# A two-layer graph kernel on one core: lots by batches, clears in pieces, a last lot on two queues, early output blocks within the groups

## The chip, the cores and the metric

The kernel runs on one core of one Trainium2 chip. The metric is the device time of one execution in microseconds. The core has TensorE (PE in the rows: matmuls, transposes), VectorE (DVE), ScalarE (ACT), GpSimd (POOL) and SyncE (SP, which only issues DMAs here). ScalarE and GpSimd also issue DMAs on queues of their own, and only GpSimd issues indirect ones.

## The reference, cut to what matters

There are 3125 nodes with 128 features and 53125 edges sorted by dst. In plain NumPy terms:

```python
h = maximum(layernorm(x), 0)
side = segment_sum(edge_weight[:, None] * h[src], dst)   # written by _spmm(vals, rows=src, cols=dst): rows gathered by dst, summed by src
x = x + (h + 3 * side) / 4
h = maximum(layernorm(x), 0)
m = h[src] + edge_attr_128
ex = exp(m - segment_max(m, dst)[dst])
agg = segment_sum(m * ex / segment_sum(ex, dst)[dst], dst)
x = x + relu(agg @ mlp_w.T + mlp_b) * scale + h
```

In the first layer `_spmm` gathers `h[dst]` and sums by `src`; in the second, `h[src]` is gathered and everything is reduced by `dst`.

## The kernel before, in words

Nodes stand in 25 blocks of 125; blocks go in 7 chunks of 4 (`CHUNKS`, the last has one block) and, at the end, in 9 chunks of 3 (`OUTS`). Edges stand in 104 groups of 512 (4 lanes of 128). `m` holds the edge features of 8 groups.

**Scatter stage.** Step n of 104 takes one group (in the order `ORDER`): TensorE makes its messages from a window of 64 rows of `h` (L1014), ScalarE weighs them (L770) into one of 8 slots `msg`, and GpSimd scatters the 512 rows with four indirect DMAs (L676) into `sorted_table` in DRAM, sorted by the block of `src`. `sorted_table` is divided into 7 lots (`LOTS`: classes of 8 groups, partitions, rows for each partition, least count). Since a lot's room is larger than what it gets, its spare places are cleared beforehand by one DMA for each lot, issued by ScalarE from `zeros` (`clear_lot`, in steps 2, 8, 12, 16, 20, 24; the first one before the first normalisation). Once all groups of a lot have landed, SyncE reads it back in units (`load_unit`, L515; 97 units, ring of 6), VectorE compares the node column (`pick_unit`, L1273), TensorE multiplies (`sum_unit`, L963), and VectorE adds each chunk into `xs` (`add_side`, L1286). `SPANS` says at which steps the units of a lot are summed; each engine works in program order, so a step can stand behind a unit that hasn't arrived. The last lot's 7 units come after all steps; there every second unit is compared on GpSimd (L687).

**Second normalisation.** For each chunk: statistics on VectorE (L1188, L1191), square root on ScalarE, scale and shift on VectorE, rows on ScalarE (`normalize`, L725), and SyncE writes them to `h2_table`. When all are written, GpSimd starts the second stage.

**Edge stage.** GpSimd gathers four lanes for each group (L697, 4 landing slots). VectorE adds them to the edge features (L1445), TensorE transposes (L1075) into one of two banks `ps_mt`, ScalarE copies them out (L793), VectorE scans forwards and backwards for the maxima (L1418, L1422), TensorE forms the exponents (L1051, L1053), ScalarE takes them (L837, L840) and makes the comparison matrix `oh` (L800 four times, L806), VectorE multiplies (L1429), TensorE sums (L1065) and VectorE adds into the accumulators (L1437). The steps overlap as a software pipeline (`pipeline`), each engine with its lag.

**End.** Output chunks 0 to 5 (`EARLY`) are complete 20 groups before the end. Within the last 16 groups and the drain they get their logarithm and exponential (L852, L856), their aggregate (L1452 to L1459, odd t from 3), their matrix product (L1084) and their relu (L847). Their multiplication by `scale` (`scale_back`, L1094), last addition (`finish`, L1467) and stores (L578, two DMAs for each chunk) come after the last group, ahead of the same work for chunks 6 to 8.

## Time and profile before

| | |
|---|---|
| runs shown | 1167.26, 1172.07, 1172.00 us, median 1172.0 |
| the profiled execution | 1171.4 us, its span 1169.6 us |
| TensorE, weight loads | 948.1 us (81%), 785.7 us (67%) |
| GpSimd | 832.9 us (71%) |
| VectorE, ScalarE | 732.6 us (63%), 569.0 us (49%) |
| mean DMA | 126 GB/s |
| first scatter, last scatter | 30.3, 564.4 us |
| first gather, last gather | 606.9, 1130.6 us |

The span has four stretches: a head until the first scatter, the scatter stage, a middle in which the last lot is read and normalised, the edge stage with its end. No engine is busy over the whole of it, so the shares don't name the bound; it is read stretch by stretch.

### The profile page before, as it was taken

How to read it: one execution, taken by the hardware profiler on the slowest of the kernel's cores; microseconds unless marked ns; L12 is line 12 of the kernel's file. 1: busy time of each engine (PE TensorE's matmuls, PEld its weight loads, DVE VectorE, ACT ScalarE, POOL GpSimd, SP SyncE). 2: the span in 40 equal slices, each digit the busy share in tenths (PEclk: the TensorE clock that was granted, in tenths of full speed). 3: DMA queues.
4: the chain of work that ended last, by engine and by line, in shares of the span. 5: the costliest groups of instructions: out<-in, count | busy, mean ns of one | idle time of the engine just before them, and what ended most of it. 6: DMA issues, size and time to landing. Idle time of an engine off the chain costs nothing.

```text
span 1169.6 us, 19640 instructions
## 1 busy us (share of the span) xinstructions
PE 948.1 (81%) x5407; PEld 785.7 (67%) x5407; DVE 732.6 (63%) x1150; ACT 569.0 (49%) x1764; POOL 832.9 (71%) x907
## 2 busy tenths in 40 slices
PE   3995699999999999997336878778787788787886
PEld 2764577787888888887335666666666666665665
DVE  8433355544553454676266888788777778778984
ACT  3331123322222222231045777777777777778774
POOL 6777567777777777777447777777777777777750
PEclk9999675766665567898777999999999999999988
DMA  6797855643444355674222433333333333333312
GB/s 198 173 208 200 217 122 144 185 122 99 132 124 121 103 151 168 186 211 157 100 89 80 109 105 107 104 99 105 108 105 108 103 99 105 108 106 97 96 45 57
DMA packets 91254, 147.83 MB, mean 126 GB/s; under 512 B 19240, under 2 KB 46904, under 8 KB 91186
## 3 DMA queue, kind: packets, MB, share of 16 engines
q1 hardware_dynamic: 57810, 73.84, 22.7%
q0 software_dynamic: 26848, 55.60, 16.1%
q10 hardware_dynamic: 6528, 17.60, 7.0%
q8 instruction: 29, 0.48, 0.2%
q14 instruction: 39, 0.32, 0.1%
HBM read 97.12 MB, written 49.84 MB: 126 GB/s over the span
## 4 chain that ended last, share of the span: by engine, by line
POOL 36%; PE 35%; issue 14%; DMA 7%; DVE 4%; ACT 2%; SPq 1%; ACTq 0%; DVEq 0%; POOLq 0%
POOL msg L697 33%; PE ps_sum L963 15%; PE ps_b L1014 11%; DMA ring<-sorted_table 6%; PE ps_cap L934 3%; PE ps_mt L970 3%; POOL sorted_table L676 3%; DVE bank L1295 1%; POOL bank L687 1%; PE ps_sum L960 1%; PE ps_cap L914 1%; DMA sorted_table<-msg,place_t 1%; PE ps_sum L1065 1%; DVE stats L1188 0%; DVE bank L1273 0%
## 5 line engine op out<-in xcount | busy, mean ns | idle before, releaser
L676 POOL DMA_INDIRECT sorted_table<-msg,place_t x416 | 398.5, 958 | 143.5 <-issue 122.9
L697 POOL DMA_INDIRECT msg<-h_table,rows x416 | 398.3, 957 | 138.7 <-issue 125.8
L770 ACT ACTIVATE msg<-ps_b,w_t 128x128 f32<-128x128 f32 x416 | 118.6, 368 | 373.8 <-PE ps_b L1014 369.9
L1065 PEld LDWEIGHTS ps_sum<-bank 128*128 128x128 f32 x1664 | 209.5, 198 | 59.0 <-issue 53.6
L963 PE MATMUL ps_sum<-ring,bank 120*125 120x128 f32 (+2 forms) x1200 | 214.1, 348 | 32.0 <-DVE bank L1273 18.2
L963 PEld LDWEIGHTS ps_sum<-ring,bank 120*125 120x125 f32 (+2 forms) x1200 | 201.1, 257 | 40.6 <-issue 33.1
L1065 PE MATMUL ps_sum<-bank 128*128 128x64 f32 x1664 | 203.3, 277 | 2.9 <-DVE bank L1429 2.9
L1295 DVE TENSOR_SCALAR bank<-ps_mt,part_col 64x512 f32<-64x512 f32 x104 | 77.1, 742 | 201.4 <-PE ps_mt L970 201.4
L1014 PE MATMUL ps_b<-hwin,bank 64*128 64x128 f32 x832 | 171.5, 367 | 13.2 <-DVE bank L1295 12.7
L1014 PEld LDWEIGHTS ps_b<-hwin,bank 64*128 64x128 f32 x832 | 145.8, 261 | 34.3 <-DVE bank L1295 22.2
L1422 DVE TENSOR_TENSOR_SCAN bank<-ps_cap,bank 128x511 f32<-128x511 f32 x104 | 133.2, 1281 | 3.7
L1445 DVE TENSOR_TENSOR m<-m,msg 128x512 f32<-128x512 f32 x104 | 72.5, 697 | 98.0 <-DMA msg<-h_table,rows 98.0
L1418 DVE TENSOR_TENSOR_SCAN bank<-ps_cap,bank 128x512 f32<-128x512 f32 x104 | 132.7, 1276 | 0.4
L1273 DVE TENSOR_TENSOR bank<-ps_mt,ring 120x625 f32<-120x625 f32 (+4 forms) x94 | 87.5, 943 | 58.7 <-DMA ring<-sorted_table 57.7
L1043 PE MATMUL ps_cap<-cap_g,identb 104*128 104x512 bf16 x104 | 42.1, 404 | 99.2 <-DVE bank L1422 99.0
L1053 PE MATMUL ps_b<-m,minus 128*128 128x512 f32 x208 | 117.2, 648 | 0.0
L800 ACT ACTIVATE far<-iota_w,rel_minus 128x64 f32<-128x64 f32 x416 | 110.6, 342 | 0.0
L1043 PEld LDWEIGHTS ps_cap<-cap_g,identb 104*128 (+1 forms) x104 | 10.1, 97 | 121.1 <-issue 95.9
L793 ACT COPY bank<-ps_mt 128x512 f32<-128x512 f32 x104 | 61.1, 588 | 57.8 <-PE ps_mt L1075 57.3
L1075 PE MATMUL ps_mt<-ident,m 128*128 128x128 f32 x416 | 64.4, 278 | 17.9 <-DVE m L1445 17.7
L1429 DVE TENSOR_TENSOR bank<-m,ps_b 128x512 f32<-128x512 f32 x104 | 69.5, 668 | 10.0 <-ACT ps_b L840 9.1
L1051 PEld LDWEIGHTS ps_b<-ident,bank 128*128 128x128 f32 x416 | 67.7, 205 | 4.8 <-issue 1.9
(156 smaller groups left out, 1005.3 us busy)
## 6 DMA issues: line engine op xcount, KB each, us to landing
m<-in_edge_attr_dram SPq DMA_DIRECT2D x103, 256.0 KB, 2.7
ring<-sorted_table SPq DMA_DIRECT2D x50, 309.4 KB
sorted_table<-m ACTq DMA_DIRECT2D x4, 2887.5 KB, 19.8
ring<-sorted_table SPq DMA_DIRECT2D x24, 462.0 KB
ring<-sorted_table SPq DMA_DIRECT2D x18, 470.2 KB
sorted_table<-msg,place_t POOLq DMA_INDIRECT x416
msg<-h_table,rows POOLq DMA_INDIRECT x416
sorted_table<-m ACTq DMA_DIRECT2D x3, 1650.0 KB, 12.8
```

Source lines behind the costliest of these rows:

```text
L676: nc.gpsimd.indirect_dma_start(sorted_table[:, :], bass.IndirectOffsetOnAxis(ap=place_t[:, n, j:j + 1], axis=0), msg[:, s, j, :], None).th ...
L697: nc.gpsimd.indirect_dma_start(gathered[:, g % LANDING, j, :], None, h2_table[:, :], bass.IndirectOffsetOnAxis(ap=rows[:, g, j:j + 1], axi ...
L770: copied = nc.scalar.activation(msg[:, s, j, 0:D], ps_b[:, b, j, :], ACT.Copy, scale=w_t[:, g, j:j + 1])
L800: nc.scalar.activation(far[:, j, :], iota_w[:, :], ACT.Abs, bias=rel_minus[:, bass.ds(g, 1), j:j + 1].rearrange("p a j -> p (a j)")) \
L963: mm = pe.matmul(ps_sum[0:NP_, k % 2, at:at + D], picks[0:of, t, i * wide + r, :], ring[0:of, u % RING, i * wide + r, 0:D], start=(r == 0 ...
L1014: mm = pe.matmul(ps_b[:, b, j, :], here[:, b, j, :], hwin[:, s, :], start=True, stop=True)
L1053: pe.matmul(ps_b[:, b, :, :].rearrange("p j c -> p (j c)"), minus[:, :], m[:, (k - 2) % SLOTS, :, :].rearrange("p j c -> p (j c)"), start= ...
L1065: mm = pe.matmul(ps_sum[:, b, q * WINDOW:(q + 1) * WINDOW], ec[:, b, q, j, :], oh[:, b, j, :], start=(j == 0), stop=(j == LANES - 1))
L1273: nc.vector.tensor_tensor(picks[0:of, u % PICKS, 0:wide, :], nodes[0:of, :].rearrange("p (a n) -> p a n", a=1) .to_broadcast([of, wide, NP_]),
L1295: nc.vector.tensor_scalar(here[:, n % 2, :, :], ps_mt[0:WINDOW, 0, :].rearrange("p (e j) -> p j e", j=LANES), part_col[0:WINDOW, 0:1], Non ...
L1418: nc.vector.tensor_tensor_scan(now, ps_cap[:, 0, :], mt[:, b, :], before, ALU.min, ALU.max).then_inc(scan_done, 1)
L1422: nc.vector.tensor_tensor_scan(back, ps_cap[:, 0, GROUP - 1:0:-1], back, mx[:, c, GROUP - 1:GROUP], ALU.min, ALU.max) \
```

## The change

- `LOTS` now counts batches of 4 groups. The last lot of 8 groups becomes two lots of 4, each with 80 partitions of 2 rows (least count 32). `SPANS` moves lot 4 to steps 96 to 104, lot 5 to 104 to 108, and the new lot 6 to 108 to 112.
- Each lot is cleared in five DMAs of 5 blocks, spread from step `CLEAR_FROM` to `CLEAR_TO` (steps 1 to 5 for lot 1, 8 to 19 for lot 2, 24 to 41, 48 to 65, 72 to 83, 88 to 92, and 96 to 97 for the last). `zeros` has its own memory, so SyncE no longer waits for the clears before it loads edge features.
- The last lot's units are read by SyncE (even) and ScalarE (odd).
- Chunks 5 and 6 of the second normalisation get their rows on VectorE (`norm_rows`).
- The logarithm and the exponential come from one function table, loaded before the edge stage; after the last group they alternate by chunk.
- `oh` of the last three groups is made on GpSimd.
- All transposes go to one bank of `ps_mt`; the other is the bank for `scale_back` of chunks 0 to 5, which, with `finish`, is done within the groups (TensorE at even t from 6, VectorE at odd t from 7), so that their stores can be issued then. The short stores of chunks 6 to 8 are issued by ScalarE.

Some semaphores are merged as well, and the branch that is taken only when the windows don't suffice is adapted; neither is shown.

```diff
@@ -48,12 +48,14 @@
 ROW = 132
-LOTS = ((1, 114, 2, 100), (2, 112, 4, 224), (3, 120, 5, 376), (3, 120, 5, 376), (2, 112, 4, 224), (1, 114, 2, 100),
-        (1, 114, 2, 100))
+LOTS = ((2, 114, 2, 100), (4, 112, 4, 224), (6, 120, 5, 376), (6, 120, 5, 376), (4, 112, 4, 224), (2, 114, 2, 100),
+        (1, 80, 2, 32), (1, 80, 2, 32))
...
 CLEARERS = 32
+ACT_CHUNKS = 5
+LAST_MATCHES = 3
...
@@ -87,12 +89,12 @@
     BN = BATCH * NBLK
-    assert PER_CLASS * CLASSES == G and PER_CLASS % BATCH == 0 and sum(a for a, _, _, _ in LOTS) == CLASSES
+    assert PER_CLASS * CLASSES == G and PER_CLASS % BATCH == 0 and sum(a for a, _, _, _ in LOTS) == NB
...
     LOT_LEAST = [least for _, _, _, least in LOTS]
-    LOT_END = [PER_CLASS * sum(a for a, _, _, _ in LOTS[:q + 1]) for q in range(len(LOTS))]
+    LOT_END = [BATCH * sum(a for a, _, _, _ in LOTS[:q + 1]) for q in range(len(LOTS))]
...
@@ -105,10 +107,19 @@
+    PIECES = [(a, a + 5) for a in range(0, NBLK, 5)]
+    CLEAR_FROM = [0] + [max(1, LOT_END[q - 2] if q >= 2 else 1) for q in range(1, len(LOTS))]
+    CLEAR_TO = [0] + [LOT_END[q - 1] - 2 for q in range(1, len(LOTS))]
+    def clears_at(n):
+        return [(q, piece) for q in range(1, len(LOTS)) for i, piece in enumerate(PIECES)
+                if CLEAR_FROM[q] + i * (CLEAR_TO[q] - CLEAR_FROM[q]) // len(PIECES) == n]
...
     FIRST_OF = [min(u for u in range(len(UNITS)) if UNITS[u][0] == q) for q in range(len(LOTS))] + [len(UNITS)]
-    SPANS = ((16, 28), (32, 52), (56, 78), (80, 96), (96, 107), (107, 111))
+    SPANS = ((16, 28), (32, 52), (56, 78), (80, 96), (96, 104), (104, 108), (108, 112))
...
@@ -249,12 +260,13 @@
+        rel_last = sb("rel_last", [P, LAST_MATCHES, LANES])
...
         ends = sb("ends", [1, 2, GROUP], I32)
-        zeros = m[:, :, :, :].rearrange("p s j c -> p (s j c)")[:, 0:ZEROS]
+        zeros = sb("zeros", [WINDOW, ZEROS])[:, :]
...
@@ -426,8 +437,11 @@
         def back_bank(c, n):
-            return (ps_cap[0:NP_, c % 2, 0:n] if c % 4 < 2
+            return (ps_mt[0:NP_, 1, 0:n] if c < EARLY else ps_cap[0:NP_, c % 2, 0:n] if c % 4 < 2
                     else ps_b[0:NP_, c % 2, :, :].rearrange("p j e -> p (j e)")[:, 0:n])
+        def made_last(g):
+            return isinstance(g, int) and g >= G - LAST_MATCHES
...
@@ -449,6 +463,18 @@
+        def read_unit(eng, u):
+            q, c, some = UNITS[u]
+            if u == FIRST_OF[q] or q == LAST and u == FIRST_OF[q] + 1:
+                for s in range(SLOTS):
+                    eng.wait_ge(scattered[s], 16 * LANES * len(range(s, LOT_END[q], SLOTS)))
+                eng.wait_ge(cleared[q], 16 * len(PIECES))
+            if u >= RING:
+                eng.wait_ge(unit_summed, u - RING + 1)
+            eng.dma_start(ring[0:LOT_PARTS[q], u % RING, 0:len(some) * LOT_ROWS[q], :]
+                         .rearrange("p (b r) c -> p b (r c)", b=len(some)),
+                         sorted_rows(q, some)).then_inc(ring_loaded[u % RING], 16)
...
@@ -505,16 +531,7 @@
             def load_unit(u):
...
+                read_unit(sp, u)
...
@@ -544,14 +561,15 @@
                         sp.wait_ge(pad_cleared, 16)
-                        for q in range(len(LOTS)):
-                            sp.wait_ge(cleared[q], 16)
...
                     load_group(k, edge_attr[k * GROUP:(k + 1) * GROUP, :])
-            for u in range(FIRST_OF[LAST], len(UNITS)):
+            for u in range(FIRST_OF[LAST], len(UNITS), 2):
...
             for c, ch in enumerate(CHUNKS):
-                sp.wait_ge(h2_done, ch[-1] + 1)
+                if c < ACT_CHUNKS:
+                    sp.wait_ge(h2_done, ch[-1] + 1)
+                else:
+                    sp.wait_ge(h_last, NCH + c - ACT_CHUNKS + 1)
...
@@ -574,7 +592,7 @@
                 sp.wait_ge(out_done, c + 1)
-                for p0, p1 in PARTS:
+                for p0, p1 in PARTS[0:1 if c >= EARLY else 2]:
...
@@ -671,7 +689,7 @@
                 if n == 0 or lot_of(n) != lot_of(n - 1):
-                    pool.wait_ge(cleared[lot_of(n)], 16)
+                    pool.wait_ge(cleared[lot_of(n)], 16 * len(PIECES))
...
@@ -699,6 +717,18 @@
+            nc.gpsimd.tensor_scalar(rel_last[:, :, :], rel_minus[:, G - LAST_MATCHES:G, :], -1.0, None, ALU.mult) \
+              .then_inc(rel_turned, 1)
+            pool.wait_ge(rel_turned, 1)
+            for i in range(LAST_MATCHES):
+                g = G - LAST_MATCHES + i
+                pool.wait_ge(sums_done, g - 1)
+                if g - 2 < G - LAST_MATCHES:
+                    pool.wait_ge(oh_done, g - 1)
+                for j in range(LANES):
+                    mark = nc.gpsimd.tensor_scalar(oh[:, g % 2, j, :], iota_w[:, :], rel_last[:, i, j:j + 1], None,
+                                                   ALU.is_equal)
+                mark.then_inc(last_matched, 1)
...
@@ -720,6 +750,8 @@
                         deviation(c + 1)
+                    if c >= chunks:
+                        continue
...
@@ -737,15 +769,14 @@
                    .then_inc(lists_loaded, 16)
-            CLEAR_STEPS = (2, 8, 12, 16, 20, 24)
-            def clear_lot(q):
-                act.dma_start(spare_places(q), zeros[0:CLEARERS, 0:CLEAR_ROWS[q] * ROW]
-                             .rearrange("p (a c) -> p a c", a=1).to_broadcast([CLEARERS, NBLK, CLEAR_ROWS[q] * ROW])) \
-                  .then_inc(cleared[q], 16)
+            def clear_blocks(q, a0, a1):
+                act.dma_start(spare_places(q, a0, a1), zeros[0:CLEARERS, 0:CLEAR_ROWS[q] * ROW]
+                             .rearrange("p (a c) -> p a c", a=1)
+                             .to_broadcast([CLEARERS, a1 - a0, CLEAR_ROWS[q] * ROW])).then_inc(cleared[q], 16)
...
             act.wait_ge(zeroed, 1)
-            clear_lot(0)
+            for a0, a1 in PIECES:
+                clear_blocks(0, a0, a1)
...
@@ -770,8 +801,8 @@
                 copied.then_inc(msg_ready, 1)
-                if n in CLEAR_STEPS:
-                    clear_lot(1 + CLEAR_STEPS.index(n))
+                for q, (a0, a1) in clears_at(n):
+                    clear_blocks(q, a0, a1)
...
@@ -780,7 +811,10 @@
             nc.scalar.activation(warm[:, :], eps_col[:, :], ACT.Sqrt)
-            normalize(1, h2_done, 0)
+            for u in range(FIRST_OF[LAST] + 1, len(UNITS), 2):
+                read_unit(act, u)
+            normalize(1, h2_done, 0, ACT_CHUNKS)
+            nc.scalar.preload_act_table_set("natural_log_exp_and_others")
...
@@ -790,8 +824,8 @@
                         act.wait_ge(scan_done, g - 1)
-                    nc.scalar.copy(mt[:, b, :], ps_mt[:, b, :]).then_inc(evac_done, 1)
-                if live(2):
+                    nc.scalar.copy(mt[:, b, :], ps_mt[:, 0, :]).then_inc(evac_done, 1)
+                if live(2) and not made_last(group(i, k, 2)):
...
@@ -875,11 +909,14 @@
                 ln(OUTS[c][0] * NP_, (OUTS[c][-1] + 1) * NP_)
-            for c in range(EARLY, NOUT):
...
                 relu(c, OUTS[c], mlp_done, relu_done)
+            for c in range(EARLY, NOUT):
+                act.wait_ge(out_done, c + 1)
+                act.dma_start(blocks(out)[WIDE:NP_, OUTS[c][0]:OUTS[c][-1] + 1, :],
+                              rs[WIDE:NP_, OUTS[c][0]:OUTS[c][-1] + 1, :]).then_inc(out_written, 16)
...
@@ -1057,7 +1094,10 @@
                     pe.wait_ge(mul_done, g + 1)
-                    pe.wait_ge(oh_done, g + 1)
+                    if made_last(g):
+                        pe.wait_ge(last_matched, g - (G - LAST_MATCHES) + 1)
+                    else:
+                        pe.wait_ge(oh_done, g + 1)
...
@@ -1069,25 +1109,29 @@
                     pe.wait_ge(m_summed, g + 1)
-                    if live(2):
-                        pe.wait_ge(evac_done, g - 1)
+                    if live(1):
+                        pe.wait_ge(evac_done, g)
                     for j in range(LANES):
-                        mm = pe.transpose(ps_mt[:, b, j::LANES], m[:, k, j, :], ident[:, :])
+                        mm = pe.transpose(ps_mt[:, 0, j::LANES], m[:, k, j, :], ident[:, :])
...
-            def mlp(c, ch, relu_sem, done):
+            def mlp(c, ch, relu_sem, out_sem, done):
...
                     pe.wait_ge(relu_sem, before)
+                if c == EARLY + 1:
+                    pe.wait_ge(out_sem, EARLY)
...
                 pe.wait_ge(relu_sem, c + 1)
-                if c >= 4:
+                if 1 <= c < EARLY:
+                    pe.wait_ge(out_sem, c)
+                if c - 4 >= EARLY:
...
@@ -1099,16 +1143,16 @@
                     pe.wait_ge(agg_done, c + 1)
-                    mlp(c, OUTS[c], relu_done, mlp_done)
+                    mlp(c, OUTS[c], relu_done, out_done, mlp_done)
+                if (t - 6) // 2 in range(EARLY) and t % 2 == 0:
+                    c = (t - 6) // 2
+                    scale_back(c, OUTS[c], relu_done, out_done, back_done)
...
-            pe.wait_ge(relu_done, EARLY)
-            for c in range(EARLY):
-                scale_back(c, OUTS[c], relu_done, out_done, back_done)
...
                 pe.wait_ge(agg_done, c + 1)
-                mlp(c, OUTS[c], relu_done, mlp_done)
+                mlp(c, OUTS[c], relu_done, out_done, mlp_done)
...
@@ -1190,6 +1234,22 @@
+            def norm_rows(c, ch):
+                dve.wait_ge(shift_done, NCH + c + 1)
+                if c == ACT_CHUNKS:
+                    dve.wait_ge(h_raw, NCH)
+                    dve.wait_ge(h_last, NCH)
+                    dve.wait_ge(short_written, 16 * NCH)
+                    dve.wait_ge(h_written, 16 * NCH)
+                for a in ch:
+                    lined = nc.vector.tensor_scalar(hs[:, a, :], xs[0:NP_, a, :], rstd[:, a:a + 1], shift[:, a:a + 1],
+                                                    ALU.mult, ALU.add)
+                lined.then_inc(h_raw, 1)
+                dve.wait_ge(h_raw, NCH + c - ACT_CHUNKS + 1)
+                rows_of = hs[:, ch[0]:ch[-1] + 1, :]
+                nc.vector.tensor_scalar(rows_of, rows_of, 0.0, None, ALU.max).then_inc(h_last, 1)
...
@@ -1382,7 +1442,10 @@
                     norm_scale(1, c - 1, CHUNKS[c - 1])
+                    if c - 1 >= ACT_CHUNKS:
+                        norm_rows(c - 1, CHUNKS[c - 1])
             norm_scale(1, NCH - 1, CHUNKS[-1])
+            norm_rows(NCH - 1, CHUNKS[-1])
...
@@ -1471,13 +1535,13 @@
                     aggregate((t - 3) // 2, OUTS[(t - 3) // 2])
+                if (t - 7) // 2 in range(EARLY) and t % 2 == 1:
+                    finish((t - 7) // 2, OUTS[(t - 7) // 2], back_done, out_done)
...
-            for c in range(EARLY):
-                finish(c, OUTS[c], back_done, out_done)
...
             for c in range(EARLY, NOUT):
```

ScalarE in the scatter stage, steps 1 and 2: the clear (sorted_table<-m or <-zeros, partitions x blocks x elements) stands after a step's weighing. Before:

```order
L761 COPY msg<-zero_col 128x4x3
L764 COPY msg<-low_t 128x4
L770 ACTIVATE msg<-ps_b,w_t 128x128 x4
L761 COPY msg<-zero_col 128x4x3
L764 COPY msg<-low_t 128x4
L770 ACTIVATE msg<-ps_b,w_t 128x128 x4
L743 DMA sorted_table<-m 32x25x924
```

and now:

```order
L792 COPY msg<-zero_col 128x4x3
L795 COPY msg<-low_t 128x4
L801 ACTIVATE msg<-ps_b,w_t 128x128 x4
L773 DMA sorted_table<-zeros 32x5x924
L792 COPY msg<-zero_col 128x4x3
L795 COPY msg<-low_t 128x4
L801 ACTIVATE msg<-ps_b,w_t 128x128 x4
L773 DMA sorted_table<-zeros 32x5x924
```

One clear of 25 blocks after step 2 has become a clear of 5 blocks after each of steps 1 to 5.

TensorE in the last full step and the drain behind it (spreads of the caps L1043, L1080; exponents L1051 and L1053, L1088 and L1090; sums L1065, L1105; transposes L1075, L1115; product L1084, L1126; `scale_back` L1138). Before:

```order
L1084 MATMUL ps_cap<-bank,w_tr 128x375
L1043 MATMUL ps_cap<-cap_g,identb 128x512
L1051 MATMUL ps_b<-ident,bank 128x128 x4
L1053 MATMUL ps_b<-m,minus 128x512
L1065 MATMUL ps_sum<-bank 128x64 x8
L1075 MATMUL ps_mt<-ident,m 128x128 x4
L1043 MATMUL ps_cap<-cap_g,identb 128x512
L1051 MATMUL ps_b<-ident,bank 128x128 x4
L1053 MATMUL ps_b<-m,minus 128x512
L1065 MATMUL ps_sum<-bank 128x64 x8
L1051 MATMUL ps_b<-ident,bank 128x128 x4
L1053 MATMUL ps_b<-m,minus 128x512
```

and now:

```order
L1126 MATMUL ps_cap<-bank,w_tr 128x375
L1138 MATMUL ps_mt<-scale_diag,ring 125x128 x3
L1080 MATMUL ps_cap<-cap_g,identb 128x512
L1088 MATMUL ps_b<-ident,bank 128x128 x4
L1090 MATMUL ps_b<-m,minus 128x512
L1105 MATMUL ps_sum<-bank 128x64 x8
L1115 MATMUL ps_mt<-ident,m 128x128 x4
L1080 MATMUL ps_cap<-cap_g,identb 128x512
L1088 MATMUL ps_b<-ident,bank 128x128 x4
L1090 MATMUL ps_b<-m,minus 128x512
L1105 MATMUL ps_sum<-bank 128x64 x8
L1138 MATMUL ps_mt<-scale_diag,ring 125x128 x3
```

A `scale_back` of three matmuls now stands behind the product and, in the drain, between the sums of one group and the exponents of the last.

ScalarE after the exponentials of the last group: its rescaling (L830, L864), then logarithm (L852, L886) and exponential (L856, L890) of chunks 6 to 8. Before:

```order
L435 TENSOR_LOAD late_row
L435 ISA x2
L830 ISA
L830 ACTIVATE bank<-bank,fac 128x2
L852 ACT_TABLE_LOAD
L852 ACTIVATE ring<-bank,tiny_col 128x375 x2
L852 ACTIVATE ring<-bank,tiny_col 128x125
L856 ACT_TABLE_LOAD
L856 ACTIVATE ring<-ring 128x375 x2
L856 ACTIVATE ring<-ring 128x125
```

and now:

```order
L449 TENSOR_LOAD late_row
L449 ISA x2
L864 ISA
L864 ACTIVATE bank<-bank,fac 128x2
L886 ACTIVATE ring<-bank,tiny_col 128x375
L890 ACTIVATE ring<-ring 128x375
L886 ACTIVATE ring<-bank,tiny_col 128x375
L890 ACTIVATE ring<-ring 128x375
L886 ACTIVATE ring<-bank,tiny_col 128x125
L890 ACTIVATE ring<-ring 128x125
```

The two table loads are gone, and each exponential stands right behind its logarithm.

## Rows read from the trace of the kernel before

**Rows 1.** Page, costliest groups: count | busy us, mean ns | idle before, releasers.
```profile
L676 POOL DMA_INDIRECT sorted_table<-msg,place_t x416 | 398.5, 958 | 143.5 <-issue 122.9
...
L697 POOL DMA_INDIRECT msg<-h_table,rows x416 | 398.3, 957 | 138.7 <-issue 125.8
```

**Rows 2.** Waits of GpSimd, 120-150 and 150-200 us: total, times, longest.
```profile
POOL sorted_table L676 <- ACT msg L770: 7.9, 2, 7.6
...
POOL sorted_table L676 <- ACT msg L770: 3.3, 2, 3.0
```

**Rows 3.** Chain of waits, 60 to 145 us: start, length, what.
```profile
78.73 21.53 DMA ring<-sorted_table
...
114.97 19.40 DMA ring<-sorted_table
```

**Rows 4.** Stretches: length, busy PE PEld DVE ACT POOL, PEclk, DMA share, GB/s.
```profile
120.00:130.00 10.00, 5.24 (x34) 3.97 (x32) 3.21 (x4) 2.45 (x10) 7.66 (x8) 0.84 1.00 248
...
500.00:508.00 8.00, 8.00 (x65) 7.15 (x65) 7.38 (x13) 2.45 (x10) 6.17 (x7) 1.00 0.95 262
...
570.00:575.00 5.00, 0.90 (x4) 0.93 (x5) 1.20 (x1) 0.00 (x0) 0.00 (x0) 0.50 0.40 143
```

**Rows 5.** Timeline 560 to 606 us: start, length, engine, line [idle before <- releaser].
```profile
564.35 0.95 POOL L676 DMA_INDIRECT sorted_table<-msg,place_t  x1 [0.30 <-issue]
...
566.85 17.39 SPq L515 DMA_DIRECT2D ring<-sorted_table  x7
...
572.76 1.20 DVE L1273 TENSOR_TENSOR bank<-ps_mt,ring 114x1000 f32<-114x1000 f32 x1 [12.67 <-DMA ring<-sorted_table]
...
576.28 4.65 POOL L687 TENSOR_SCALAR bank<-iota_n,ring 114x125 f32<-114x125 f32 x8 [10.97 <-DMA ring<-sorted_table]
...
582.81 0.30 ACT L716 ACTIVATE std<-meanvar,eps_col 125x4 f32<-125x4 f32 x1 [48.78 <-DVE meanvar L1191]
...
589.93 4.62 POOL L687 TENSOR_SCALAR bank<-iota_n,ring 114x125 f32<-114x125 f32 x8 [2.16 <-DMA ring<-sorted_table]
...
594.70 4.09 PE L963 MATMUL ps_sum<-ring,bank 114*125 114x128 f32 x20 [3.05 <-POOL bank L687]
...
602.24 2.02 ACT L725 ACTIVATE hs<-xs,shift,rstd 125x128 f32<-125x128 f32 x5
```

**Rows 6.** Timeline, the last groups of the edge stage.
```profile
1130.65 0.59 ACT L793 COPY bank<-ps_mt 128x512 f32<-128x512 f32 x1
...
1133.93 0.61 PE L1075 MATMUL ps_mt<-ident,m 128*128 128x128 f32 x4
...
1143.63 1.02 PE L1053 MATMUL ps_b<-m,minus 128*128 128x512 f32 x2
...
1146.70 0.58 ACT L837 ACTIVATE bank<-ps_b 128x512 f32<-128x512 f32 x1
...
1148.67 3.68 PE L1065 MATMUL ps_sum<-bank 128*128 128x64 f32 x16 [1.81 <-DVE bank L1429]
```

**Rows 7.** Busy time by stretch, as rows 4, inside the last groups.
```profile
1130.00:1135.00 5.00, 4.57 (x31) 3.54 (x30) 4.49 (x6) 4.42 (x14) 1.23 (x2) 1.00 0.11 27
```

**Rows 8.** Timeline, after the last group.
```profile
1152.55 0.29 DVE L1437 TENSOR_TENSOR bank<-bank,ps_sum 128x128 f32 x1 [3.53 <-PE ps_sum L1065]
...
1154.29 1.28 ACT L856 ACT_TABLE_LOAD   x1
...
1154.35 12.70 SPq L578 DMA_DIRECT2D out_dram<-rs  x18
...
1154.80 1.48 PE L1094 MATMUL ps_b<-scale_diag,ring 128*125 128x128 f32 x12
...
1158.09 0.83 DVE L1452 TENSOR_TENSOR bank<-bank,ring 128x375 f32<-128x375 f32 x1
...
1159.43 0.54 DVE L1452 TENSOR_TENSOR bank<-bank,ring 128x375 f32<-128x375 f32 x1
...
1163.60 0.28 DVE L1467 TENSOR_TENSOR rs<-rs,ps_cap 125x128 f32<-125x128 f32 x1
```

54 lines of the change are left out of this document (22 added, 32 removed).

## The prediction

> **What bounds the kernel now.** I read the page first for its two costliest groups, then the waits of GpSimd, the chain of waits, and last the timeline of the places that these name. In [rows 1] GpSimd issues 416 scatters of 958 ns and 416 gathers of 957 ns, and before almost each it sits 0.30 us for nothing but issue (122.9 over 403, 125.8 over 413). So a group costs 4 x 1.26 = 5.05 us in either stage, 104 groups 525 us, and the two stages 1050 of the span's 1169.6 us. The reader is to see that GpSimd is the bound there although it is busy for 71%, and that a change elsewhere gains only in four places: where GpSimd stands still in the scatter stage, between the stages, behind the last gather, and in the head. The profiled execution took 1171.4 us, 0.6 under the median of the three runs; the sum is made against 1171.4 and moved by 0.6 at its end. A difference under 0.5% (about 6 us) is what a measurement of this kernel can't tell from no change.
>
> **Scatter stage: clears in pieces.** GpSimd stands still twice, 7.6 and 3.0 us [rows 2], for messages weighed too late; less the 0.3 of issue each, that is 10.0 us. The chain says why they are late: unit loads from the sorted table took 21.53 and 19.40 us [rows 3], while the same kind of unit of 114 partitions and 8 rows was there 5.9 us after its request when nothing else ran (request 566.85, comparison 572.76) [rows 5]. TensorE stood behind them in program order. The load ran beside the clears: from 120 to 130 us the DMA engines were busy for 1.00 of the time [rows 4]. Before, clears of six lots went out in steps 2 to 24. Now by step 24 only the clears of lots 1 and 2 have gone out, and the rest is spread to step 97. The first load still can't start before lot 0 has landed (78.73), but would be there at about 85 rather than 100, which is 15 us, and the second gains about 13; both are more than the stalls. So the stalls go: -10.0 us, bounds 0 and -10.0. ScalarE issues 40 clears instead of 7; it waits for messages at a rate that leaves it idle half the time, and at the end of the stage it had nothing to do for 48.78 us [rows 5], so the issues are hidden. The last lots' clears (steps 88 to 97) fall into a stretch where the DMA engines are already at 0.95 and 262 GB/s [rows 4]; what hides them is the same lead of ScalarE and TensorE over GpSimd: ScalarE was done at 534.0, GpSimd's last scatter began at 564.35, 30 us or 6 groups later. Adding 3.3 MB at 262 GB/s takes 13 us of it.
>
> **Between the stages: smaller last lot, two queues, rows on VectorE.** From the last scatter on (564.35, its data landed by 566.85) the order was: first unit there at 572.76, GpSimd's first comparison at 576.28 (second unit), its third one from 589.93 for 4.62 us, TensorE's sum from 594.70 [rows 5]. Between its three comparisons GpSimd waited each time for a unit (2.16 us before the third), since one unit took about 3.4 us (17.39 us for the issue of seven). A unit now has 80 x 8 rows instead of 114 x 8, 338 KB instead of 482, and the first odd one is requested at the same moment by ScalarE. By the rate of one queue (143 GB/s [rows 4]) it takes 2.4 us instead of 3.4, by the best row (262 GB/s) 1.3; so the first odd unit is there between 570.8 and 572.8, and I take 571.6, 4.7 us earlier than 576.28. The three comparisons keep their length (it goes by columns, 8 x 0.58 us) and now follow without waits: 571.6 + 3 x 4.65 = 585.5 instead of 594.55, which is -9.0 us. From there TensorE's sum, statistics, root and rows are as before; chunks 5 and 6 took ScalarE 2.02 us behind each other [rows 5], and on VectorE they begin as soon as their scale is there but still wait for the same root: -0.3. It could be less: the third comparison waits for the sums of the unit two before it, and where TensorE's granted clock is 0.50 (1.2 GHz), as in 570 to 575 us [rows 4], these would come 2 us late. Sum -9.3, bounds -6.5 and -10.5.
>
> Lot 6 is new: read while the last four groups are scattered (20 us). Lot 5's seven units (24 us at 3.4 us each) begin 38 us before the end of the scatter and occupy SyncE's queue until 14 us before it; lot 6's then take 7 x 2.4 = 17 us at one queue's rate, 3 us beyond the end, or 9 us at 262 GB/s. I cost it at nothing, and its price without the cover stands as a rival. The row behind this is that loads of 114 partitions show a DMA share of 0.40 while one of 112 partitions shows 0.95 [rows 4]. The Trainium skill, "DMA: Bandwidth & Descriptors", section on why a DMA increments its semaphore by 16, says that a DMA from SyncE or ScalarE runs on the largest number of engines up to 16 that divides its outer dimension: 6 for 114, 16 for 112 and for 80. The two shares agree with it; by that rule lot 6 costs nothing even if late, and the first odd unit would be there at 571.
>
> **Last groups: `oh` on GpSimd, early chunks finished within.** For the last group TensorE had the exponents ready at 1144.65 (1143.63 and 1.02), but ScalarE took the exponential at 1146.70 [rows 6], since `oh` stood ahead of it in its order. Without `oh` in three groups this exponential can start at once: -2.0. Against it, within these steps TensorE gets six `scale_back` (12 records in 1.48 us are two of them, 0.74 each) and VectorE six additions (about 0.55 each, as the product of the same size at 1159.43) [rows 8]. TensorE is busy 4.57 of 5 us there, VectorE 4.49 [rows 7], so 0.4 us a step is free and 0.37 on average is added, besides what falls together. I let the last three `scale_back` push the last group's exponents back by 2.2 less 0.9 of slack: +1.3, in all -0.7 at the exponential. Then the last sums, 3.68 us at the lower clock after 1.81 us of idleness [rows 6], follow sooner on the ones before; at twice the clock they would take half. I take -0.3 more: -1.0, bounds -2.5 and +1.5. The comparison matrices are made by GpSimd while it has nothing else to do; each is wanted some 4 us after it can be begun, for four operations that can't be longer than the 0.58 us of [rows 5].
>
> The single bank: transposes of a group now wait for the copy of the group before. That copy began at 1130.65, was done at 1131.24, and the next transposes began at 1133.93 [rows 6]: 2.7 us to spare in the densest stretch. Nothing.
>
> **After the last group.** Before: accumulators done at 1152.84, last addition done at 1163.88, 11.0 us [rows 8]. In it the three logarithms, a table load (1.28 us), the exponentials and then VectorE's first product only at 1158.09, since six additions stood ahead of it. Three logarithms fit between 1152.84 and 1154.29, 0.5 each; one and its exponential take 1.2 with their wait, GpSimd's product at most 0.83, VectorE's last step 0.55, so chunk 6 goes to TensorE at about +2.7 instead of +6.7 (the next chunk's product began at 1159.43). Product, relu, `scale_back` and addition of chunks 6 to 8 then need the same 4.3 us: +7.0, so -4.0. The row shows the table load starting 0.02 us after the logarithm and the exponential right behind it, so its removal is worth 1.28. The Trainium skill, "ScalarE: Activation LUTs", section "What ACT_TABLE_LOAD costs", adds a drain of about 1.38 us to each switch; by that rule this step would be worth 1.4 us more, but the trace disagrees.
>
> Stores: 18 issues took SyncE 12.70 us from 1154.35 [rows 8], 0.7 each, and the last one ended at 1167.05, 3.2 us after the last addition. Now 12 are issued earlier and the rest is split between two queues: 0.8 us after it, -2.4, bounds -1 and -2.6.
>
> **Sum:** -10.0 - 9.3 - 1.0 - 4.0 - 2.4 = -26.7, so 1144.7 for the profiled execution and 1145.3 by the median. I say 1145.
>
> **The rivals.** (1) *The scatter stalls stay*, because TensorE is late for another reason (its clock, the spread clears meeting the 0.95 stretch). For: TensorE's pace at the lower clock is hardly over GpSimd's. Against: a lead of 30 us at the end. Time 1145 + 10 = 1155. (2) *TensorE becomes the bound of the last 16 steps.* For: 0.4 us of slack a step against 0.74 every second one plus its product. Then the six `scale_back` cost their full 4.4 us instead of 1.3, and the last sums keep the lower clock: 1145 + 4 = 1149. (3) *Lots 5 and 6 are not read in time*: lot 6 ends 3 us late and its comparisons and sums stand ahead of the last lot's: 1145 + 5 = 1150. (4) *GpSimd and VectorE slow each other down* in the last groups. For: VectorE's product took 0.83 us while GpSimd's products ran and 0.54 after [rows 8]. With 12 operations of GpSimd about 2 us: 1147. The Trainium skill, "GPSIMD Engine Reference", section 1, says that the two share SBUF interfaces and contend when VectorE has two SBUF inputs; the trace agrees with 0.83 against 0.54. (5) *Slower than before: the single bank.* If elsewhere in the loop ScalarE's copy ends more than 2.7 us later relative to the next transposes, TensorE, ScalarE and VectorE form a ring, and each group takes more than 5.05 us. From that point on each 0.1 us costs 10; at 5.4 us a group the edge stage alone is 36 us longer: 1181. Against it: every group runs at GpSimd's pace with all three at 80% or less.
>
> **How the numbers follow.** Forecast 0.58 (1140 to 1149, the spread of the bounds); rival 1 0.09, rival 2 0.13, rival 3 0.09, rival 4 0.07, rival 5 0.04. Range 1139 to 1155: it takes in rivals 2 to 4 and half of rival 1. Faster by over 0.5% 0.95, within 0.5% 0.01, slower 0.04.
>
> **What would show it.** In the changed profile: unit loads between 79 and 135 us under 8 us, and no wait of GpSimd over 1 us in the scatter stage; 32 to 34 us from the last scatter to the first gather with GpSimd's three comparisons back to back; the exponential of the last group within 0.2 us of its input; under 8 us from the last accumulation to the last addition; no store backlog. The gathers must keep 1.26 us each. Any wait of a transpose for ScalarE's copy within the loop would make the forecast wrong, as would a stall of GpSimd at a lot's border.

## The result and the profile after

| | runs | median us | ratio [95% interval] |
|---|---|---|---|
| before | 9 | 1171.9 | |
| changed | 9 | 1165.5 | 0.9927 [0.9906, 0.9948] |

The kernel is faster by 0.7%, where 2.3% were forecast, and the time lies 10.5 us over the top of the range. The changed kernel's executions lie in two groups, near 1158 and near 1166 us; the profiled one (1166.3 us, span 1164.4) is of the upper group, and the experiments show in which stretch, and at which granted clock, profiles of the two groups differ. Even the lower group lies over the top of the range.

Cut at the marks that the prediction used, the two traces differ in these places (us; the middle is from the start of the last scatter to that of the first gather; differences are rounded after they were taken):

| stretch | before | changed | difference | predicted |
|---|---|---|---|---|
| start to first scatter | 30.3 | 32.9 | +2.7 | 0 |
| first to last scatter | 534.1 | 524.4 | -9.7 | -10.0 |
| middle | 42.5 | 49.4 | +6.9 | -9.3 |
| first to last gather | 523.7 | 523.7 | -0.1 | 0 |
| last gather to last accumulation done | 22.2 | 19.4 | -2.8 | -1.0 |
| from there to the last addition done | 11.0 | 9.7 | -1.4 | -4.0 |
| from there to the end | 5.7 | 4.9 | -0.8 | -2.4 |
| sum | | | -5.2 | -26.7 |

Waits of GpSimd in the changed kernel (total, times, longest), which answer to [rows 1, 2]:

```profile
POOL msg L715 <- issue: 125.5, 412, 0.3
POOL sorted_table L694 <- issue: 124.1, 407, 0.3
POOL bank L705 <- PE ps_sum L1000: 20.8, 3, 17.0
POOL msg L715 <- DMA h_table<-hs: 13.8, 1, 13.8
POOL sorted_table L694 <- ACT msg L801: 9.2, 8, 7.0
```

The stalls of 7.6 and 3.0 us are gone (the 7.0 is the wait before the first scatter), and the pace of 0.30 us between two scatters or gathers is unchanged. The first unit load of the scatter stage, 21.53 us long before [rows 3], was requested at 79.00 us and compared at 86.62, so it took at most 7.6. New is the third line: GpSimd's comparisons of the last lot wait 17.0 us for sums of TensorE. Before, they waited for loads [rows 5]. The timeline of the changed kernel's middle shows whose sums these are:

```profile
546.47 35.24 SPq L475 DMA_DIRECT2D ring<-sorted_table  x10
...
547.98 1.20 DVE L1333 TENSOR_TENSOR bank<-ps_mt,ring 114x1000 f32<-114x1000 f32 x1 [2.96 <-DMA ring<-sorted_table]
550.29 0.41 DVE L1333 TENSOR_TENSOR bank<-ps_mt,ring 114x250 f32<-114x250 f32 x1
...
555.57 20.47 PE L1000 MATMUL ps_sum<-ring,bank 80*125 80x128 f32 x100 [1.54 <-DVE bank L1333]
...
565.05 11.33 ACTq L475 DMA_DIRECT2D ring<-sorted_table  x3
...
575.37 4.66 POOL L705 TENSOR_SCALAR bank<-iota_n,ring 80x125 f32<-80x125 f32 x8 [17.05 <-PE ps_sum L1000]
...
577.61 21.66 PE L1000 MATMUL ps_sum<-ring,bank 80*125 80x128 f32 x100 [1.58 <-DVE bank L1333]
...
581.52 4.62 POOL L705 TENSOR_SCALAR bank<-iota_n,ring 80x125 f32<-80x125 f32 x8 [1.50 <-PE ps_sum L1000]
```

The first hundred multiplications are lot 6's, the second hundred the last lot's. Each takes over 20 us, and the last scatter began at 557.4, so lot 6 was hardly begun when the scatters ended. It had begun so late because lot 5 came late: VectorE waited for lot 5's units of 114 partitions (2.96 us in the row shown) and compared the last of them only at 550.29. ScalarE's first request for the last lot went out at 565.05, 7.7 us after the last scatter began: a place in the ring of 6 units is free only when the sums of the unit in it are done. The row by stretch (columns as in [rows 4]) tells at which clock:

```profile
556.80:576.80 20.00, 19.23 (x91) 18.94 (x90) 9.53 (x13) 0.00 (x0) 2.65 (x5) 0.50 0.39 101
```

TensorE was busy for 19.2 of 20 us, at a granted clock of 0.50 (1.2 GHz). In the kernel before, TensorE had no work for the first 9.8 us behind the last scatter, which began at 564.35 [rows 5]:

```profile
574.10 3.75 PE L963 MATMUL ps_sum<-ring,bank 114*125 114x128 f32 x16 [14.51 <-DVE bank L1273]
```

The head, which the prediction held to be covered; timeline of ScalarE:

```profile
5.06 5.94 ACTq L773 DMA_DIRECT2D sorted_table<-zeros  x5
11.05 0.48 ACT L746 ACTIVATE std<-meanvar,eps_col 125x4 f32<-125x4 f32 x2 [7.33 <-issue]
```

Five issues took 5.94 us ahead of the first square root. ScalarE's first rows come behind it at 11.79 us, where they came at 9.23 before, and the first scatter is later by the same 2.6 to 2.7 us. The last group and the work behind it, which answer to [rows 6, 8]:

```profile
1144.31 1.02 PE L1090 MATMUL ps_b<-m,minus 128*128 128x512 f32 x2
...
1145.37 0.60 ACT L871 ACTIVATE bank<-ps_b 128x512 f32<-128x512 f32 x1 [0.80 <-PE ps_b L1090]
...
1147.36 2.00 PE L1105 MATMUL ps_sum<-bank 128*128 128x64 f32 x16 [0.29 <-DVE bank L1493]
...
1149.56 0.29 DVE L1501 TENSOR_TENSOR bank<-bank,ps_sum 128x128 f32 x1 [1.85 <-PE ps_sum L1105]
...
1151.12 2.98 POOL L735 TENSOR_TENSOR bank<-bank,ring 128x375 f32<-128x375 f32 x3 [6.06 <-ACT ring L890]
...
1152.56 1.23 DVE L1523 SCALAR_TENSOR_TENSOR bank<-bank 128x375 f32<-128x375 f32 x1 [0.94 <-POOL bank L735]
...
1153.85 2.92 PE L1126 MATMUL ps_mt<-bank,w_tr 128*128 128x375 f32 x4 [4.49 <-DVE bank L1523]
...
1159.27 0.28 DVE L1531 TENSOR_TENSOR rs<-rs,ps_cap 125x128 f32<-125x128 f32 x1
```

The last exponential starts at its input (1144.31 + 1.02), 2 us of waiting gone as predicted, and the last sums take 2.00 us instead of 3.68, at a granted clock of 1.0 until 1150.8 us (before, it was 0.5 from 1148.0 us on). Behind them chunk 6 reaches TensorE 4.0 us after the last accumulation, not 2.7: the first of GpSimd's three products takes 1.34 us and VectorE's step behind it 1.23.

### The profile page after: what moved, and what is told of

The parts are those of the page before. It is cut to its first block, busy times and chain, and to the rows that moved or that the text cites. A ratio compares the mean times of both kernels' runs of the same rounds, so it can differ in the third digit from the quotient of the medians.

```text
span 1164.4 us, 19919 instructions
## 1 busy us (share of the span) xinstructions
PE 973.6 (84%) x5505; PEld 811.9 (70%) x5505; DVE 743.7 (64%) x1174; ACT 559.1 (48%) x1740; POOL 839.1 (72%) x920
## 4 chain that ended last, share of the span: by engine, by line
PE 42%; POOL 35%; issue 12%; DVE 6%; DMA 3%; ACTq 1%; ACT 1%; DVEq 0%; SPq 0%; POOLq 0%
POOL msg L715 33%; PE ps_sum L1000 18%; PE ps_b L1051 12%; PE ps_cap L971 4%; PE ps_mt L1007 3%; POOL sorted_table L694 3%; DMA ring<-sorted_table 2%; DVE bank L1355 1%; PE ps_sum L997 1%; DVE bank L1333 1%; PE ps_cap L951 1%; PE ps_sum L1105 1%; ACTq L773 1%; PE ps_b L1090 0%; DMA msg<-h_table,rows 0%
## 5 line engine op out<-in xcount | busy, mean ns | idle before, releaser
L1000 PE MATMUL ps_sum<-ring,bank 120*125 120x128 f32 (+3 forms) x1300 | 241.6, 360 | 20.3 <-DVE xs L1346 11.9
L1000 PEld LDWEIGHTS ps_sum<-ring,bank 120*125 120x125 f32 (+3 forms) x1300 | 228.5, 269 | 28.7 <-issue 15.6
L1105 PEld LDWEIGHTS ps_sum<-bank 128*128 128x128 f32 x1664 | 205.0, 194 | 54.1 <-issue 52.9
L1105 PE MATMUL ps_sum<-bank 128*128 128x64 f32 x1664 | 198.9, 273 | 0.3 <-DVE bank L1493 0.3
L1051 PE MATMUL ps_b<-hwin,bank 64*128 64x128 f32 x832 | 174.1, 371 | 13.4 <-DVE bank L1355 12.5
L1051 PEld LDWEIGHTS ps_b<-hwin,bank 64*128 64x128 f32 x832 | 148.1, 265 | 34.8 <-DVE bank L1355 21.2
L1080 PE MATMUL ps_cap<-cap_g,identb 104*128 104x512 bf16 x104 | 42.1, 405 | 102.3 <-DVE bank L1486 102.3
L1090 PE MATMUL ps_b<-m,minus 128*128 128x512 f32 x208 | 114.4, 634 | 0.0
L1333 DVE TENSOR_TENSOR bank<-ps_mt,ring 120x625 f32<-120x625 f32 (+6 forms) x101 | 94.8, 951 | 20.6 <-DMA ring<-sorted_table 17.3
L834 ACT ACTIVATE far<-iota_w,rel_minus 128x64 f32<-128x64 f32 x404 | 107.4, 341 | 0.0
L1080 PEld LDWEIGHTS ps_cap<-cap_g,identb 104*128 (+1 forms) x104 | 10.1, 97 | 124.1 <-issue 100.8
L1115 PE MATMUL ps_mt<-ident,m 128*128 128x128 f32 x416 | 64.7, 279 | 17.8 <-DVE m L1509 17.7
L1088 PEld LDWEIGHTS ps_b<-ident,bank 128*128 128x128 f32 x416 | 67.4, 205 | 3.5 <-issue 1.4
```

What stands on the lines that cost most here:

```text
L834: nc.scalar.activation(far[:, j, :], iota_w[:, :], ACT.Abs, bias=rel_minus[:, bass.ds(g, 1), j:j + 1].rearrange("p a j -> p (a j)")) \
L1000: mm = pe.matmul(ps_sum[0:NP_, k % 2, at:at + D], picks[0:of, t, i * wide + r, :], ring[0:of, u % RING, i * wide + r, 0:D], start=(r == 0 ...
L1051: mm = pe.matmul(ps_b[:, b, j, :], here[:, b, j, :], hwin[:, s, :], start=True, stop=True)
L1090: pe.matmul(ps_b[:, b, :, :].rearrange("p j c -> p (j c)"), minus[:, :], m[:, (k - 2) % SLOTS, :, :].rearrange("p j c -> p (j c)"), start= ...
L1105: mm = pe.matmul(ps_sum[:, b, q * WINDOW:(q + 1) * WINDOW], ec[:, b, q, j, :], oh[:, b, j, :], start=(j == 0), stop=(j == LANES - 1))
L1333: nc.vector.tensor_tensor(picks[0:of, u % PICKS, 0:wide, :], nodes[0:of, :].rearrange("p (a n) -> p a n", a=1) .to_broadcast([of, wide, NP_]),
```

## The experiments

All runs by the same marks. Times and ratios are of each run's own comparison with the kernel before on the same chip (before there: 1170.5 for the first four rows, 1177.8 for the next four, 1170.4 for the next four, 1173.9 for the last three). "Stalls" is what GpSimd's waits of more than 1 us inside the scatter stage exceed its usual 0.3 us by. On the chip of the second four the gathers themselves were slower (966 to 979 ns each in the four profiles, 955 to 962 in all others), which adds 4 to 9 us to the time and none to the stretches shown. c1_half6 and c2_half67 leave out every second row in the sums of one and two lots, so their outputs are not the reference's; they price work and are no kernels to use.

| run | us | ratio [95%] | first scatter | scatter stage (stalls) | middle | gather to accumulation |
|---|---|---|---|---|---|---|
| e0_after | 1160.3 | 0.992 [0.990, 0.994] | 31.5 | 524.4 (0) | 54.2 | 19.3 |
| e1_head | 1155.3 | 0.990 [0.987, 0.994] | 30.3 | 524.6 (0) | 40.5 | 19.5 |
| e2_lots7 | 1159.6 | 0.991 [0.989, 0.993] | 32.2 | 524.2 (0) | 42.6 | 19.5 |
| e3_lots7w | 1153.3 | 0.985 [0.983, 0.987] | 32.4 | 524.6 (0) | 35.1 | 21.0 |
| b1_lots7w | 1162.8 | 0.988 [0.986, 0.990] | 32.3 | 527.4 (2.7) | 35.7 | 21.8 |
| e4_best | 1161.3 | 0.986 [0.984, 0.988] | 33.2 | 525.5 (0) | 35.4 | 20.9 |
| e5_lots8w | 1163.8 | 0.988 [0.986, 0.990] | 32.4 | 524.1 (0) | 38.7 | 22.0 |
| e6_onedma | 1167.5 | 0.993 [0.990, 0.995] | 31.0 | 525.4 (0) | 42.4 | 19.5 |
| e4_again | 1152.5 | 0.985 [0.983, 0.986] | 30.9 | 525.3 (0) | 35.4 | 19.5 |
| t1_products | 1151.6 | 0.984 [0.982, 0.985] | 30.4 | 525.3 (0) | 35.4 | 19.5 |
| t2_oh | 1153.7 | 0.987 [0.983, 0.991] | 30.3 | 524.1 (0) | 35.6 | 24.5 |
| b2_lots116 | 1191.1 | 1.017 [1.015, 1.019] | 30.4 | 542.4 (18.0) | 56.0 | 23.3 |
| e0_third | 1166.2 | 0.993 [0.989, 0.996] | 33.0 | 524.5 (0) | 47.9 | 23.0 |
| c1_half6 | 1161.1 | 0.991 [0.987, 0.994] | 31.1 | 525.5 (0) | 40.3 | 22.4 |
| c2_half67 | 1154.7 | 0.984 [0.982, 0.987] | 32.9 | 525.3 (0) | 35.7 | 19.3 |

**The changed kernel again, and with a single clear at the head.**

> The changed kernel, nothing edited, in the same call as the three below, so that they can be compared with it. Its executions lie near 1158 and near 1166 us. If the 7.5 us between them are TensorE's granted clock in the middle stretch (lot 6 and the last lot summed at 0.5, in the profile at hand, from 556.8 to 631.9 us), a profile from the faster ones has granted clock 1.0 somewhere between 556 and 600 us, the first gather near 600 instead of 606.8, and everything else alike. If they are something else (GpSimd's pace), the first gather lies in the same place and the stages are longer by some us.

> The changed kernel, but lot 0 is cleared with one DMA again instead of five. Theory: the five issues at the head took ScalarE 5.94 us, ahead of its first square root, where one took 0.34, and GpSimd's first scatter moved from 30.3 to 32.9 us by that. So the first square root comes about 5.6 us earlier, the first scatter at 30.3, the whole 2.6 us shorter than the changed kernel. Rival: the first scatter is late because the clears' data or the merged semaphores hold it; then it stays near 32.9 and the time stays.

```diff
-            for a0, a1 in PIECES:
-                clear_blocks(0, a0, a1)
+            clear_blocks(0, 0, NBLK)
...
```

The profile of e0_after fell into the upper group (1169.0 us), that of e1_head into the lower (1154.2). Timeline of e1_head:

```profile
5.03 0.34 ACTq L773 DMA_DIRECT2D sorted_table<-zeros  x1
...
552.91 3.73 PE L999 MATMUL ps_sum<-ring,bank 80*125 80x128 f32 x32 [1.54 <-DVE bank L1332]
...
556.93 3.76 PE L999 MATMUL ps_sum<-ring,bank 80*125 80x128 f32 x32 [0.29 <-DVE xs L1345]
...
560.90 4.20 PE L999 MATMUL ps_sum<-ring,bank 80*125 80x128 f32 x36 [0.21 <-DVE xs L1345]
...
564.85 9.26 POOL L705 TENSOR_SCALAR bank<-iota_n,ring 80x125 f32<-80x125 f32 x16 [8.99 <-PE ps_sum L999]
```

The same hundred multiplications of lot 6 take 3.7 + 3.8 + 4.2 = 11.7 us here, since the granted clock was 1.0 from 545.1 to 569.0 us; in e0_after it was 0.5 from 559.5 to 631.1, and they took 20.8. The middle is 40.5 against 54.2 us. In e0_after lot 6 also began later against the last scatter (2.6 us behind it, in e1_head 2.0 us ahead of it), as lot 5's last sums already took 7.2 us there instead of 4.2. That is the difference between the two groups as far as profiles show it, with e1_head standing for the lower one, since no profile of the changed kernel itself fell into it; e0_third (upper group) has 47.9 us and 0.5 from 556.2 to 631.3. What sends an execution to the one or the other side was not found. Even at the higher clock the middle is 40.5 us, 2.0 less than before and not 9.3.

The head: the issue takes 0.34 us again, the first rows come at 9.23 and the first scatter at 30.3, as the theory said. Over all profiles of changed kernels ScalarE's first rows come between 10.05 and 11.89 us with five clears (eight profiles, 11.2 on the mean) and between 9.23 and 9.61 with one (six, 9.3), so the clears cost this place 1.9 us on the mean and 2.6 in the profile of the changed kernel. The first scatter follows 21.0 to 21.7 us later in all of them but e4_best, where a wait of 3.06 us for VectorE's statistics puts it at 33.2. In the time this gain can't be told apart from that of the middle: the medians lie 5.0 us apart.

**Seven lots, and 112 partitions.**

> The changed kernel with the seven lots and their steps as before (the last one of 8 groups with 114 partitions), still cleared in pieces and its units on two queues. Theory A (the eighth lot is the cost: its 100 multiplications on TensorE took 20.47 us at granted clock 0.5 and stood from 555.6 to 576 ahead of the last lot's): GpSimd's first comparison of the last lot comes within 12 us of the last scatter instead of 18, the middle falls from 49.5 to between 36 and 42.5 us, the time by 7 to 13 us. Theory B (the clock alone is the cost, and stays at 0.5 through the middle whatever the lots): the middle still takes 47 us or more, since one lot's sums at 0.5 take 20 us. Theory C (two queues share the engines and gain nothing): the comparisons wait for each unit as before, the middle takes 42 us.

> As the run with seven lots, with 112 partitions (least count 96) for the small lots 0, 5 and 6 instead of 114 (100). Theory: a load of 112 partitions has 16 engines and one of 114 has 6 (DMA share 0.95 against 0.40 in the trace of before), so a last unit of 474 KB takes 1.8 us or less instead of 3.4, lot 5 is read some 12 us sooner, GpSimd's three comparisons follow each other without a wait, and the middle is 3 to 5 us shorter than with 114. Rival: the units of 114 partitions are bound by the queue and not by the number of engines; then the loads take as long and the middle is the same within 1 us.

```diff
-LOTS = ((2, 114, 2, 100), ..., (2, 114, 2, 100), (1, 80, 2, 32), (1, 80, 2, 32))
+LOTS = ((2, 114, 2, 100), ..., (2, 114, 2, 100), (2, 114, 2, 100))     # e2; e3 has (2, 112, 2, 96) for these three
-    SPANS = (..., (96, 104), (104, 108), (108, 112))
+    SPANS = (..., (96, 107), (107, 111))
```

Theory C holds: with 114 partitions the second queue brought nothing, the middle is 42.6 as in the kernel before with one queue (42.5), and GpSimd waits for loads again. The eighth lot is a cost too, since in the upper group the middle took 48 to 54; but the median is only 0.6 us under e0_after's, where theory A had 7 to 13. A stretch and two rows of e2_lots7, then the same of e3_lots7w:

```profile
572.00:577.00 5.00, 3.25 (x16) 3.20 (x16) 3.05 (x10) 0.21 (x1) 3.02 (x6) 0.50 0.41 146
```

```profile
569.03 4.66 POOL L705 TENSOR_SCALAR bank<-iota_n,ring 114x125 f32<-114x125 f32 x8 [11.61 <-DMA ring<-sorted_table]
...
575.66 4.62 POOL L705 TENSOR_SCALAR bank<-iota_n,ring 114x125 f32<-114x125 f32 x8 [1.98 <-DMA ring<-sorted_table]
```

```profile
567.00:572.00 5.00, 4.70 (x23) 4.43 (x22) 3.14 (x10) 0.30 (x1) 4.98 (x10) 0.50 0.82 218
```

```profile
564.92 9.30 POOL L705 TENSOR_SCALAR bank<-iota_n,ring 112x125 f32<-112x125 f32 x16 [7.04 <-DMA ring<-sorted_table]
```

Two queues move 146 GB/s at a share of 0.41, one queue had 143 at 0.40 [rows 4]. Two partitions fewer for each load take the middle from 42.6 to 35.1 us (7.5, where 3 to 5 were expected): the first comparison starts 8.0 us after the last scatter instead of 12.6, and the second follows it at once.

**One number in the kernel before, to both sides.**

> The kernel before, with 112 partitions (least count 96) instead of 114 (100) for the small lots 0, 5 and 6, nothing else. In the changed kernel with seven lots the same edit took the middle from 42.65 to 35.11 us. Theory: the number of engines per load (16 for 112 partitions, 6 for 114) is the cause, also with one queue; then the seven loads at the end take some 10 us instead of 24, GpSimd's comparisons follow each other, and the middle falls from 42.5 to between 34 and 37 us. The two stalls of the scatter stage (9.8 us) come from loads of lot 0 beside the clears; with 16 engines they shrink, and in the best case go: time 1170.5 less 6 to 17 us. Rival: with one queue the loads stay bound by that queue, and nothing moves by more than 1 us.

> The kernel before with 116 partitions (least count 104) instead of 114 (100) for lots 0, 5 and 6: 1.8% more bytes for each load. Theory (the number of engines is the largest divisor of the partition count up to 16: 4 for 116, 6 for 114, 16 for 112): the DMA share while the last lot is read falls from 0.40 to about 0.25 and its bandwidth from 140 to about 95 GB/s, a unit takes 5.1 us instead of 3.4, and the middle grows from 42.5 to between 50 and 56 us; the scatter stalls grow as well. Time 1.008 to 1.025 of the kernel before. Rival (bytes or the layout decide, and 112 is fast for another reason): the share stays 0.40 and the middle within 1 us of 42.5.

```diff
-LOTS = ((1, 114, 2, 100), (2, 112, 4, 224), ..., (1, 114, 2, 100), (1, 114, 2, 100))
+LOTS = ((1, 112, 2, 96), (2, 112, 4, 224), ..., (1, 112, 2, 96), (1, 112, 2, 96))     # b1; b2: (1, 116, 2, 104)
```

A stretch of b1_lots7w while the last lot is read, and one of b2_lots116, then GpSimd's waits in b2_lots116:

```profile
566.50:571.50 5.00, 3.75 (x16) 3.48 (x16) 2.27 (x3) 0.00 (x0) 3.79 (x7) 0.50 1.11 292
```

```profile
580.00:600.00 20.00, 10.75 (x67) 10.43 (x67) 6.52 (x15) 0.30 (x1) 4.65 (x8) 0.77 0.27 94
```

```profile
POOL bank L687 <- DMA ring<-sorted_table: 28.6, 3, 16.9
POOL sorted_table L676 <- ACT msg L770: 27.8, 10, 14.7
```

So 112, 114 and 116 partitions give DMA shares of 1.11, 0.40 and 0.27, bandwidths of 292, 143 and 94 GB/s [rows 4 for 114], middles of 35.7, 42.5 and 56.0 us, and stalls of 2.7, 10.0 and 18.0 us. So the stalls of the scatter stage hang on the number of partitions too, and not on the clears alone. By the rule in the Trainium skill, "DMA: Bandwidth & Descriptors", section "Why a DMA increments its semaphore by 16 and not by 1" (the largest divisor of the outer dimension up to 16), these are 16, 6 and 4 engines, and the shares agree with it. Both runs came out as the theory said, the 15 us of b1_lots7w near the upper end of its 6 to 17. By the ratios to the kernel before, each on its own chip, this edit of `LOTS` alone is worth more (0.988 [0.986, 0.990]) than the whole change (0.993 [0.991, 0.995]).

It also prices two parts of the change. b1_lots7w has one queue and ScalarE's rows for chunks 5 and 6, e4_best has two queues and VectorE's rows; their middles are 35.7 and 35.4 us. They differ by 0.3 us, no more than e4_best and e3_lots7w do, so both parts together bring nothing that can be told. The same page of the Trainium skill says, in "Issuing engines are not separate DMA queues", that transfers run on the same 16 DMA engines whichever engine starts them; e2_lots7 agrees with its 146 GB/s.

**Both gains together; eight lots with 112 partitions; clears of one piece.**

> The changed kernel with seven lots, 112 partitions for the small ones, and lot 0 cleared by one DMA: both gains together. If they add, the first scatter is at 30.3 to 31, the middle at 35 us, and the time 2.0 to 2.6 us under the 1153.3 of the run without the single clear: 1151. If the clock in the middle takes it back, the middle is 37 us or more and the time stays at 1153.

> The changed kernel with its eight lots, but 112 partitions (least count 96) for lots 0 and 5. Theory (lot 6 was late because lot 5's loads of 114 partitions, about 4 us each, kept SyncE's queue until 552 us): lot 5's units now land within 2 us each, lot 6 is summed during the last scatters, GpSimd's first comparison of the last lot comes 7 us after the last scatter instead of 18, and the middle takes 32 to 36 us, the time 1146 to 1150. Rival (TensorE's work is what counts: an eighth lot is 100 more multiplications and weight loads, 20.5 us at granted clock 0.5, and they can't begin before the four groups before the last four have landed): the middle stays at 40 to 49 us, in two groups of executions as now.

> The changed kernel with one DMA for each lot's clear instead of five (lot 0 too), at the step at which the first of the five was issued: 1, 8, 24, 48, 72, 88, 96. Theory (the late issue removed the stalls, not the small size): the scatter stage keeps 524.4 us without a wait of GpSimd over 1 us, the first scatter comes at 30.3, and the time is the 2.6 us of the head lower. Rival (a large clear stands ahead of the unit loads): GpSimd stalls again for 3 to 10 us near the first lot's loads.

```diff
-    PIECES = [(a, a + 5) for a in range(0, NBLK, 5)]
+    PIECES = [(0, NBLK)]      # e6_onedma alone
```

e4_best has the middle expected, but its first scatter is at 33.2 and its ratio, like that of e4_again, is e3_lots7w's: the head's gain doesn't show. e5_lots8w is the other half of the account of the middle. Its lot 6 begins 11.4 us ahead of the last scatter (556.52), in the changed kernel 1.8 us:

```profile
545.07 3.73 PE L1000 MATMUL ps_sum<-ring,bank 80*125 80x128 f32 x32 [1.54 <-DVE bank L1333]
...
550.21 14.27 PE L1000 MATMUL ps_sum<-ring,bank 80*125 80x128 f32 x68 [1.40 <-DVE xs L1346]
...
564.16 4.66 POOL L705 TENSOR_SCALAR bank<-iota_n,ring 80x125 f32<-80x125 f32 x8 [6.68 <-DMA ring<-sorted_table]
```

The first comparison comes 7.6 us after the last scatter, as the theory said, although the granted clock was 0.5 from 550.9 to 615.7 us. The middle is 38.7 us, between the theory's 32 to 36 and the rival's 40 to 49, and 9.2 to 15.5 us under those of the upper group. So, as far as one profile on another chip tells, lot 5's slow loads were a cause of the late middle as large as lot 6's multiplications, whose halving is below. What is left, 3.3 us over e4_best on the same chip, goes with the last lot's multiplications, which ran at 0.5 here, while e4_best had 1.0 from 575.4 to 589.1 us; whether the eighth lot's work keeps the clock down was not tried apart. In e6_onedma there is no stall although each clear is one large DMA (its time doesn't show the head's gain either, 0.993): that clears are issued later removed the stalls, and their size had no part in it (`zeros` in its own memory, which this run keeps, was not tried apart).

**TensorE's share of the middle, tried directly.**

> The changed kernel once more, nothing edited, to have it on one chip with the next two: ratio to the kernel before 0.992, middle 40 us where TensorE's granted clock is 1.0 between 545 and 569 us, 49 to 54 us where it is 0.5 there.

> The changed kernel, but TensorE makes only the first of the two multiplications for each block in lot 6 (the second rows of its partitions are left out of the sums; loads, comparisons and additions stay): 50 instead of 100 records, at 0.5 some 10.2 us instead of 20.5. Theory (TensorE's multiplications of lot 6 hold the last lot up): the first comparison of the last lot on GpSimd, which waits for a unit of lot 6, starts within 13 us of the last scatter, and the middle falls from 49 to between 37 and 43 us, in the executions in which it was 49 or more. Rival (lot 6's units come too late by their loads): the middle stays within 3 us of the changed kernel's.

> The same with only the first multiplication of each block in the last lot too: 50 records instead of 100 in each of the two lots. Theory: the middle falls by up to 10 us more against the run with lot 6 halved alone if TensorE bounds the last lot too; with GpSimd's three comparisons of 4.62 us, 14 us in all, and the units' loads as the next bound, I expect 5 to 9 us more, a middle of 31 to 36 us. Rival (GpSimd's comparisons bound the last lot): the middle moves by less than 2 us against the run with lot 6 halved alone.

```diff
+                    rows = 1 if q == LAST - 1 else wide       # c2_half67: q >= LAST - 1
-                    for r in range(wide):
+                    for r in range(rows):
...
```

Rows of c1_half6, then of c2_half67:

```profile
565.75 4.68 POOL L705 TENSOR_SCALAR bank<-iota_n,ring 80x125 f32<-80x125 f32 x8 [8.18 <-DMA ring<-sorted_table]
...
567.74 21.66 PE L1001 MATMUL ps_sum<-ring,bank 80*125 80x128 f32 x100 [1.75 <-DVE bank L1334]
```

```profile
568.44 13.90 POOL L705 TENSOR_SCALAR bank<-iota_n,ring 80x125 f32<-80x125 f32 x24 [9.33 <-PE ps_sum L1001]
```

Halving lot 6's multiplications takes the middle from 47.9 to 40.3 us, and the first comparison from 16.5 to 9.1 us after the last scatter. The granted clock was 0.5 over this stretch in both (from 556.2 us, and from 554.5), and lot 6 began 2.9 us ahead of the last scatter in both, so the difference is the work. Halving the last lot's as well takes it to 35.7, 4.6 us more (5 to 9 were expected), and the three comparisons follow each other without a wait, which is what the prediction had drawn for the change itself. Both rivals fall as they stood, "lot 6's units come too late by their loads" and "the comparisons bound the last lot". That the loads had no part does not follow, since lot 5's were the same in these runs; e5_lots8w, which changes them and lot 0's alone, has a middle 9.2 us shorter than e0_third's. The late middle needed both, lot 5's slow loads, which let lot 6 begin 2 us ahead of the last scatter, and 20 us of multiplications behind that.

**The end.**

> The same kernel as the run before with seven lots, 112 partitions and the single clear at the head, to have it on one chip with the next ones: ratio to the kernel before between 0.982 and 0.986, middle 35.1 to 35.4 us, 9.5 us from the last accumulation to the last addition.

> The same with the products of chunks 6 to 8 on VectorE instead of GpSimd (undoes nothing of the change; GpSimd had them before too). Theory (the two slow each other down: GpSimd's first product took 1.35 us and VectorE's next step 1.23 instead of 0.55): VectorE's steps take 0.55 each, chunk 6 goes to TensorE 1.65 us after its exponential instead of 2.75, and the last addition comes 0.6 to 1.2 us earlier after the last accumulation (8.3 to 8.9 us instead of 9.5). Rival (VectorE alone is the longer way: 3 x 1.65 us in a row against two engines): chunk 8 comes later by what chunk 6 gains, and the 9.5 us stay within 0.3.

> The same with the comparison matrix of the last three groups on ScalarE again, as in the kernel before. Theory (without it the last group's exponential starts at its input): from the last gather to the last group's exponential 16.4 us become 17.5 to 18.4, and the last accumulation comes 1 to 2 us later. Rival (TensorE sets the pace of these groups, its exponents come no sooner): the exponential and the last accumulation stay within 0.5 us of 16.4 and 20.9 us after the last gather.

```diff
-                if c < EARLY:
-                    nc.vector.tensor_tensor(acc_t[:, 1, n0:n1], ..., guess[:, n0:n1], ALU.mult)
+                nc.vector.tensor_tensor(acc_t[:, 1, n0:n1], ..., guess[:, n0:n1], ALU.mult)   # t1; GpSimd's three go
```

```diff
-            return isinstance(g, int) and g >= G - LAST_MATCHES
+            return False      # t2; GpSimd's loop over the last groups goes
```

Timeline of t1_products behind the last group:

```profile
1138.66 0.55 DVE L1516 SCALAR_TENSOR_TENSOR bank<-bank 128x375 f32<-128x375 f32 x1
...
1139.27 3.19 PE L1120 MATMUL ps_mt<-bank,w_tr 128*128 128x375 f32 x4 [3.44 <-DVE bank L1516]
```

VectorE's step takes 0.55 us instead of 1.23 and chunk 6 is ready 1.7 us after its exponential, as the theory had it. VectorE's last step for chunk 8 ends 5.3 us after the last accumulation instead of 5.8, so the rival (chunk 8 comes later) did not come. The last addition comes only 0.4 us sooner (9.4 us after the last accumulation against 9.8, where 0.6 to 1.2 were expected): TensorE's products of chunks 6 and 7 span 3.19 us (2.92 in the changed kernel, 1.94 before, at a clock of 1.0) at a granted clock of 0.50, which begins 1 us after the last accumulation and lasts 6.8 us in this run as in e4_again. In t2_oh the last exponential starts 19.3 us after the last gather and the accumulation is done at 24.5, against 15.0 and 19.5 in e4_again: more than expected. But this last stretch lies anywhere between 19.3 and 23.0 us in the profiles that share the changed end, the medians differ by 1.2 us only, and the two intervals overlap, with t2_oh's executions between 1151.2 and 1160.3. The profile speaks for a gain of up to 5 us by `oh` on GpSimd; by the times it can't be told from none, and its size stays open.

**The best version** is t1_products (0.984 [0.982, 0.985]), with e4_again (0.985) inside its interval: the change with seven lots, 112 partitions and one clear at the head. By the ratios it is faster than both kernels; e3_lots7w, the nearest that ran on one chip with the changed kernel, took 1153.3 us against 1160.3 there.

## Why the prediction was wrong, step by step

- **Scatter stalls, -10.0:** -9.7. Right in size, and the cause named (the load beside the clears) is one of two: the late issue alone removes the stalls (e6_onedma), and 112 partitions with the clears as before leave 2.7 of them (b1_lots7w). The pieces count for nothing. Rival 1 did not come.
- **Between the stages, -9.3:** the step that failed, and +6.9 in its place. Two sentences did it. The first: "Lot 6 is new ... I cost it at nothing". Its loads were weighed there; its sums are named only in rival 3, which prices them and the late loads together at 5 us. An eighth lot is 100 multiplications more, 20.5 us at the clock of 0.50 or 11.7 at 1.0, and it can't begin before its own groups have landed, four groups (20 us) before the end. It began later still, 1.8 us before the last scatter, since lot 5's units were compared 4.2 to 4.8 us apart and not 3.4, the last of them at 550.29, 7 us before the last scatter, where the prediction had SyncE's queue free 14 us before the end. So rival 3 came in kind, at three times its price. Halving lot 6's work gave 7.6 us back, and lot 5 at 112 partitions left a middle of 38.7 at the lower clock. The prediction had taken the clock of [rows 4] only as 2 us of lateness. The second: "the first odd one is requested at the same moment by ScalarE". It was requested at 565.05, 7.7 us after the last scatter began, because the ring's places were taken by lot 6, where e2_lots7 and e4_best with seven lots have 2.5 us; so the rate between one queue's 143 and the best row's 262 GB/s, from which the 571.6 was worked out, did not decide it. Where it did decide, with 114 partitions, it went by the partitions of a load and not by the queue; the prediction cited that rule ("costs nothing even if late") and left lot 5 at 114. Rows on VectorE and two queues brought nothing that can be told (0.3 us).
- **Head, 0:** +2.7 in the profile, of which the five issues are 2.6 (1.9 by the mean of profiles). "So the issues are hidden" held for the loop, where ScalarE has slack, and not ahead of its first square root.
- **Last groups, -1.0:** -2.8. The exponential comes 1.2 us sooner after the last gather and not 0.7, so the price of 1.3 us for three `scale_back` was too high by half a microsecond. The larger part is the "-0.3 more" for what follows: it measured -1.7, almost all of it the last sums, 2.00 us instead of 3.68, which the prediction had seen ("at twice the clock they would take half") and hardly counted. Rival 2 did not come in this profile. In e0_third, where the granted clock was 0.50 shortly ahead of the last gather, the accumulation was done only after 23.0 us, so it can.
- **After the last group, -4.0:** -1.4, mis-sized. Chunk 6 reached TensorE at +4.0 instead of +2.7, since GpSimd's first product took 1.34 us and not "at most 0.83", and VectorE's step beside the next one 1.23 instead of 0.55 (rival 4, in the end and not in the last groups), and the way from there to the last addition took 5.7 us instead of 4.3, with TensorE's products at the lower clock.
- **Stores, -2.4:** -0.8. The backlog went, and the last issue ends at 1160.20, 0.65 us after the last addition, as "0.8 us after it" says. But from the start of the last issue to the kernel's end it is 4.7 us (1159.74 on), and it was 4.6 before (1164.99 on): that last issue of 2.06 us, where this one took 0.47, had overlapped the store's own way, and counting it by its end made 2.4 us out of less than one.
- **Single bank, gathers:** nothing, as said. Rival 5 did not come.

So the term of GpSimd's own waits in the scatter stage was good, and the miss of 21.5 us is the middle with 16.2, the head with 2.7, the end with 4.2 and the scatter stage with 0.3, less 1.8 in the last groups and 0.1 in the gathers.

## What to carry to other kernels

Price a new piece of work on every engine that it touches, at the lower of the two clocks that the trace shows: the loads of an extra lot were weighed here, its matrix products were not. And ask when it can begin: it stands in order behind the slowest load ahead of it, and holds the buffers that the next work needs. Before a second queue or smaller transfers are tried, look at the DMA share of the load itself; where it stands at a fixed fraction, change the outer dimension first (114 to 112 here, a multiple of 16), since one number did what the second queue didn't. Work behind an engine's slack is free only where that slack is, so ask it again for the first and the last instructions.

## What the runs showed that was not expected

- Loads of 116, 114 and 112 partitions: 94, 143 and 292 GB/s. Two queues with 114: 146.
- Five clears issued in a row kept ScalarE's queue for 5.94 us, one clear of the same bytes 0.34.
- On one chip, middles of 40.5 and 54.2 us in two kernels that differ only in the head (e1_head, e0_after), with the granted clock in the middle as the difference in the records. Within each of e2_lots7, e3_lots7w, e4_best and e4_again the executions lie within 5 us of each other, in e0_third within 13.5.
- A VectorE step took 1.23 us beside GpSimd's products and 0.55 without them (t1_products). The Trainium skill, "GPSIMD Engine Reference", section 1, on SBUF interfaces that the two share, agrees with it in kind.
